# A two-layer state-space and feed-forward kernel: first unit by one in-projection matmul and VectorE taps, its softplus and copies per channel half

## The chip, the cores and the metric

One Trainium2 chip, one of its cores. The metric is the device time of one execution in microseconds (us). The engines of the core are named as in the profile: PE (TensorE, matmuls; PEld is its weight loads), DVE (VectorE), ACT (ScalarE), POOL (GpSimd) and SP (SyncE, which only issues DMAs here). Each has its own instruction queue and works through it in order; they wait for each other by semaphores.

## What is computed

Four batches of 256 tokens. `x` is 4 x 256 x 256, the context `ctx` 4 x 256 x 128. Two layers. In each, a selective state-space model runs over the context; its output, gated by a normalised `x`, is added to `x`; then a feed-forward part follows (layer 0: gated with 1024 hidden units; layer 1: eight experts of 176, two chosen by token). All is fp32. The state-space part, per layer:

```python
x = einsum('bld,ed->bel', ctx, in_proj_w)               # 256 channels
xc = causal depthwise conv of 4 taps over x              # conv_w
u = silu(xc + conv_b)
dt_lo, Bm, Cm = split(x_proj_w @ u)                      # 8, 16, 16 rows
delta = softplus(dt_proj_w @ dt_lo + dt_proj_b)
state = state * exp(delta * A) + (delta * u) * B_t       # over 256 tokens, 16 states a channel
y = sum over states of state * C_t
y = (y + D * u) * silu(z)
```

## The kernel before

**Tiling.** The 256 channels are two halves of 128 (`HV`), a half has four groups of 32 channels (`NG`). A *block* is one group's 32 channels times 4 states on 128 partitions, with 4 states x 256 tokens along the free axis (1024 columns). A *pass* is a layer and a batch, 8 blocks: blocks 0 to 3 are the first half's groups, 4 to 7 the second's. There are nine passes in `ORDER`, the last batch's second layer being split into two halves of tokens (`FIRST`, `SECOND`): 72 blocks. `UNITS` are the groups of batches for which convolution, projections and softplus are done together: unit 0 is layer 0 batch 0, unit 1 layer 0 batch 1, unit 2 layer 1 batches 0 and 1, and so on.

**A block.** SP copies `val` (delta and delta times u) into `spread` so that the 32 channels of a group stand on all four quarters of the partitions (`fill`, L554), four DMAs a group, 16 a pass. B and C rows go through memory (`store_bc`) and come back broadcast over the partitions as `bcrep` (`load_rep`, four DMAs). ACT makes the decays in PSUM (`decay`, four Exp of 256), POOL the product delta u times B (`times_b`), DVE the scan (`scan`), DVE or POOL the product with C (`times_c`, by the table `C_ON_POOL`), and PE sums the states (`sum_half`).

**A unit.** PE folds the taps into the in-projection: `scale_taps` (DVE) multiplies the weights by each tap, and `conv` runs four shifted matmuls a half. ACT applies Silu (unit 0 and 1) or Tanh and Copy, with DVE finishing (`conv_u`). `project_x` and `project_dt` follow on PE, then softplus as max(v, 0) + log(1 + exp(-|v|)) with a correction of the rounding: Abs, Exp, Ln on ACT and the steps "lost", "log", "delta", "delta_u" of `val_chain` on DVE (unit 0) or POOL (the others), both halves at once.

**Gates.** silu(normalised x) is made by groups of `GATES`: statistics on DVE, four small steps on POOL (`power`), and on ACT `gate_silu`, two Silu a batch between two loads of activation tables.

**Order.** The order of every engine's queue is written out in the table `SLOT`: each step has a slot number, each block eight slots, and `schedule` sorts the steps into slots; every engine walks through the slots and issues its own steps. So all that an engine does stands in one fixed sequence, and moving a step means changing its number. Before the loop PE opens the accumulators with two matmuls of zeros (L732), ACT loads the first batch's context and weights, and SP issues the other loads; the taps are ahead of all others.

The order around the first scan on ACT, before (a number behind a name is the unit, pass or block): conv_silu 0, keep_x 0, dt_abs 0, dt_exp 0, dt_ln 0, gate_silu of batches 0 and 1, conv_silu 1, seed_y 0, gate_silu of batches 2 and 3, conv_silu 2, decay 0, keep_x 1, dt_abs 1, decay 1.

## Time and profile before

| | us |
|---|---|
| median of 3 runs | 367.1 (366.01 to 370.63) |
| profiled execution | 371.45 |
| its span in the trace | 368.6 |
| PE busy | 322.0 (87%) |
| DVE busy | 287.1 (78%) |
| POOL busy | 273.8 (74%) |
| ACT busy | 262.2 (71%) |

The profile is one execution, recorded by the hardware. Times in its views count from the span's start. A busy time says nothing of what an engine waits for; the timeline gives in brackets the idle time before an instruction and what ended it. PE's fp32 matmul stands as two records, so "x16" under PE is eight matmuls. The DMA issues (SPq) are the time that the queue takes to issue, not the transfer.

### The profile page before, as it was taken

What the parts mean: (1) busy time and instruction counts of PE and PEld (TensorE: products, weight loads), DVE (VectorE), ACT (ScalarE), POOL (GpSimd) and SP (SyncE); (2) the same over time, 40 slices, a digit from 0 to 9 for tenths busy, and PEclk for the clock granted to TensorE, in tenths of its full rate; (3) what the DMA queues carried; (4) which work ended last, traced back from release to release, by engine and by line L of the source; (5) the groups of instructions that cost most, each with busy time, mean ns of one, the idle gap of its engine ahead of it and who ended that gap; (6) DMA issues with size and microseconds to landing.
All of it is one profiled execution on the core that took longest, in us unless ns stands there. A gap on an engine that the chain in (4) does not pass through costs nothing.

```text
span 368.6 us, 5571 instructions
## 1 busy us (share of the span) xinstructions
PE 322.0 (87%) x1700; PEld 217.1 (59%) x1700; DVE 287.1 (78%) x402; ACT 262.2 (71%) x561; POOL 273.8 (74%) x212
## 2 busy tenths in 40 slices
PE   3877498649988989599889999999999999999996
PEld 2642143237666647345664667778877756776765
DVE  1170998899989979869998789989999779966130
ACT  2499998877756989868765889854687786743271
POOL 0117999999999999789974999999999467331211
PEclk9989599858999999889989999999999999999999
DMA  7369756963874530018332530078230114000000
GB/s 227 115 159 227 307 110 152 318 259 98 193 145 108 121 106 17 1 33 196 87 86 57 122 102 15 2 167 153 54 76 11 29 30 115 2 15 17 0 14 14
DMA packets 33437, 37.42 MB, mean 102 GB/s; under 512 B 3288, under 2 KB 31896, under 8 KB 32640
## 3 DMA queue, kind: packets, MB, share of 16 engines
q1 hardware_dynamic: 33120, 36.81, 38.7%
q10 hardware_dynamic: 288, 0.26, 0.3%
q8 instruction: 13, 0.21, 0.3%
q14 instruction: 16, 0.13, 0.1%
HBM read 18.97 MB, written 1.31 MB: 55 GB/s over the span
## 4 chain that ended last, share of the span: by engine, by line
PE 23%; POOL 19%; issue 8%; DVE 4%; ACT 4%; POOLq 0%; ACTq 0%; DVEq 0%
POOL ring L1184 9%; PE gen L696 8%; PE gen L727 4%; POOL ring L1197 4%; PE hp L696 3%; POOL hid L1204 3%; PE yps L645 2%; PE gen L716 2%; DVE ring L993 1%; ACT upc L921 1%; ACT hp L847 1%; POOL rstd L1213 1%; POOL val L508 1%; POOL val L503 1%; POOL val L518 1%
## 5 line engine op out<-in xcount | busy, mean ns | idle before, releaser
L1184 POOL TENSOR_TENSOR ring<-spread,bcrep 128x1024 f32<-128x1024 f32 (+2 forms) x72 | 151.4, 2118 | 4.5 <-DMA spread<-val 3.7
L847 ACT ACTIVATE hp<-spread,par 128x256 f32<-128x256 f32 (+2 forms) x288 | 115.5, 443 | 25.0 <-DVE ring L1000 16.3
L993 DVE TENSOR_TENSOR_SCAN hp<-hp,ring 128x1024 f32<-128x1024 f32 (+2 forms) x53 | 104.3, 1968 | 3.5 <-POOL ring L1184 2.0
L696 PE MATMUL gen<-w,xnt 128*128 128x352 f32 x216 | 74.1, 484 | 6.5 <-ACT upc L921 4.1
L1204 POOL TENSOR_TENSOR hid<-th,upc 128x352 f32<-128x352 f32 (+1 forms) x25 | 26.2, 1052 | 47.5 <-ACT upc L921 27.8
L696 PEld LDWEIGHTS gen<-w,xnt 128*128 128x128 f32 x216 | 39.7, 195 | 32.1 <-ACT upc L921 6.2
L1000 DVE TENSOR_TENSOR ring<-hp,bcrep 128x1024 f32<-128x1024 f32 (+1 forms) x53 | 56.0, 1057 | 0.8
L993 DVE TENSOR_TENSOR_SCAN ring<-hp,ring 128x1024 f32<-128x1024 f32 x19 | 43.3, 2282 | 3.9 <-ACT hp L847 3.9
L1197 POOL TENSOR_TENSOR ring<-ring,bcrep 128x1024 f32<-128x1024 f32 x19 | 44.7, 2356 | 0.0
L613 PE MATMUL gen<-ctxt,hid 128*128 128x512 f32 (+1 forms) x64 | 31.7, 658 | 12.9 <-DVE hid L1123 7.7
L727 PE MATMUL gen<-w,hid 128*128 128x256 f32 x176 | 39.9, 381 | 0.1
L645 PE MATMUL yps<-ring,par 128*32 128x256 f32 (+1 forms) x576 | 34.4, 382 | 2.4 <-POOL ring L1197 1.7
L727 PEld LDWEIGHTS gen<-w,hid 128*128 128x128 f32 x176 | 32.7, 190 | 6.3 <-ACT hid L931 1.0
L691 PE MATMUL gen<-xnt,wg 128*128 128x256 f32 x128 | 31.8, 400 | 1.8 <-ACT xnt L891 1.8
L691 PE MATMUL gen<-xnt,wu 128*128 128x256 f32 x128 | 31.1, 392 | 1.1 <-DVE th L1057 1.1
L613 PEld LDWEIGHTS gen<-ctxt,hid 128*128 128x128 f32 x64 | 15.1, 243 | 28.2 <-issue 27.1
L716 PE MATMUL gen<-wd,hid 128*128 128x256 f32 x128 | 28.9, 381 | 1.6 <-POOL hid L1204 0.8
L645 PEld LDWEIGHTS yps<-ring,par 128*32 128x32 f32 x576 | 18.5, 116 | 18.8 <-issue 13.5
L1057 DVE SCALAR_TENSOR_TENSOR th<-th,gen 128x352 f32<-128x352 f32 (+1 forms) x41 | 23.5, 577 | 7.2 <-ACT th L906 6.8
L691 PEld LDWEIGHTS gen<-xnt,wg 128*128 128x128 f32 x128 | 24.8, 199 | 7.1 <-ACT xnt L891 2.7
L691 PEld LDWEIGHTS gen<-xnt,wu 128*128 128x128 f32 x128 | 24.6, 196 | 7.3 <-issue 2.4
L906 ACT ACTIVATE th<-gen 128x352 f32<-128x352 f32 (+1 forms) x41 | 20.6, 507 | 11.3 <-PE gen L696 7.9
(118 smaller groups left out, 399.3 us busy)
## 6 DMA issues: line engine op xcount, KB each, us to landing
spread<-val SPq DMA_DIRECT2D x112, 128.0 KB, 2.3
bcrep<-bc_rows SPq DMA_DIRECT2D x32, 256.0 KB, 6.5
w<-w_t SPq DMA_DIRECT2D x3, 1408.0 KB, 8.7
spread<-val SPq DMA_DIRECT2D x32, 64.0 KB, 2.0
xs<-x SPq DMA_DIRECT2D x2, 512.0 KB, 7.5
wg<-w_gate_t SPq DMA_DIRECT2D x1, 1024.0 KB, 5.1
wu<-w_up_t SPq DMA_DIRECT2D x1, 1024.0 KB, 6.9
wd<-w_down_t SPq DMA_DIRECT2D x1, 1024.0 KB, 9.0
```

The costliest lines, as they stand in the source:

```text
L613: last = nc.tensor.matmul(ps[:, 0:L * nb], wconv[:, lay * HV + h, k, :], ctxt[:, b0:b0 + nb, k:k + L], start=(k == 0), stop=(k == DC - 1))
L645: last = nc.tensor.matmul(yps[GC * g:GC * (g + 1), h, 0:k], sely, states(ring[:, (NG * n + g) % NR], p, k)[:, m, :], start=False, stop=(m ...
L691: last = nc.tensor.matmul(ps[:, a * L:(a + 1) * L], w[:, k, (2 * j + a) * P:(2 * j + a + 1) * P], tokens(p)[:, k, :], start=(k == 0), stop ...
L696: last = nc.tensor.matmul(ps[:, 0:EC], tokens(p)[:, k, i * P:(i + 1) * P], w[:, k, EC * c:EC * (c + 1)], start=(k == 0), stop=(k == KX - 1))
L716: last = nc.tensor.matmul(ps[:, t * DX:(t + 1) * DX], hid[:, p % 2, k, t * P:(t + 1) * P], wd[:, k, :], start=(k == 0), stop=(k == HID // ...
L727: last = nc.tensor.matmul(ps[:, 0:DX], hidt[t][:, k, :], w2[:, k, :], start=(k == 0), stop=(k == NK - 1))
L847: ins = nc.scalar.activation(states(hp[k % 2][:], p, n)[:, m, :], spread[:, g, 0, h, 0:n], ACT.Exp, scale=aneg[:, a:a + 1])
L993: nc.vector.tensor_tensor_scan(by_b if c_on_pool(k) else tile, tile, by_b, 0.0, ALU.mult, ALU.add)\
L1000: nc.vector.tensor_tensor(states(ring[:, k % NR], p, step_of(p)), states(hp[k % 2][:], p, n)[:, :, n - step_of(p):n], rows_bc(p, 1), ALU.m ...
L1184: ins = nc.gpsimd.tensor_tensor(to, spread[:, g, 1, h, 0:n].unsqueeze(1).to_broadcast([P, NM, n]), rows_bc(p, 0), ALU.mult)
L1197: nc.gpsimd.tensor_tensor(tile, tile, rows_bc(p, 1), ALU.mult)\
L1204: nc.gpsimd.tensor_tensor(hidden_cols(p, j), buffer(th, first_group(p) + j, p), buffer(upc, pool_groups(p, j) - 1, p), ALU.mult).then_inc( ...
```

## The change

- **First unit.** `conv` of unit 0 is one matmul a half with the plain in-projection; DVE applies the four taps (`conv_taps`), ACT reads their result for Silu. Unit 1 goes by Tanh like the later ones (`BY_TANH`).
- **Dummy matmuls.** PE runs 8 matmuls of ones ahead of the first convolution (`keep_warm`), 8 more and the opening of the sums behind it.
- **Loads.** SP issues in_proj, the first part of the parameters and dt_proj, waits for in_proj, and then issues x, the rest of the parameters, the taps and the rest. The second half of x is issued after `load_rep(1)`.
- **Softplus by halves.** For unit 0 Abs, Exp, Ln run per half on one table set, DVE's chain is `make_pos`, `make_lost`, `make_delta` per half, and the copies are `first_fill(h, g)`: 16 DMAs of half the size for each half of the channels. The rest of that half's semaphores are new (`spread_half`).
- **First B and C rows.** POOL issues them (`load_first_rep`), four DMAs for B and four for C. The first product with B is DVE's (`first_product`).
- **Unit 1's** four `val_chain` steps are DVE's instead of POOL's.
- **Feed-forward weights** `wg`, `wu`, `wd` are issued right behind the second half's copies, ahead of `load_rep(1)`.
- **Gate groups**: that of batches 2 and 3 of layer 0 (passes 4 and 5) stands fourth instead of second. A gate group's statistics, `power` and `gate_silu` go with it.
- **Tables.** Three hidden products leave POOL for DVE (one of pass 0, two of pass 8), and the product with C of block 53. All slot numbers are new.

The order on ACT after: conv_silu 0, keep_x 0, Exp of A, first_abs, first_exp, first_ln of half 0, first_abs, first_exp of half 1, conv_silu 1, first_ln of half 1, keep_x 1, gate_silu of batches 0 and 1, conv_silu 2, dt_abs 1, decay 0, keep_x 2, decay 1. On DVE: conv_taps, gate_stats, scale_taps 0, make_a, first_pos, first_lost, first_delta of half 0, scale_taps 1, conv_u and gate_aggr, first_pos, first_lost of half 1, first_product, first_delta of half 1, conv_u 2, scan 0.

```diff
-GATES = ((0, 1), (4, 5), (2,), (3,), (6,), (FIRST,))
+GATES = ((0, 1), (2,), (3,), (4, 5), (6,), (FIRST,))
-HIDDEN_ON_POOL = ((0, 0, 1, 1),
+HIDDEN_ON_POOL = ((0, 0, 1, 0),
...
-                  (0, 0, 1, 1))
+                  (0, 0, 0, 0))
...
-             (1, 0, 0, 0, 1, 1, 1, 0),
+             (1, 0, 0, 0, 1, 0, 1, 0),
...
-BY_TANH = {2, 3, 4}
+BY_TANH = {1, 2, 3, 4}
...
         def _(sync):
+            sync.dma_start(inp[:, 0:HV], in_proj_t[:, 0:HV]).then_inc(in_proj, 16)
+            sync.dma_start(par[:, 0:NPAR0], params[:, 0:NPAR0]).then_inc(in_par, 16)
+            sync.dma_start(dtp[:], dt_proj_t).then_inc(in_dtp, 16)
+            sync.wait_ge(in_proj, 16)
+            sync.dma_start(xs[:, 0:2 * TT], x[:, 0:2 * TT]).then_inc(in_x[0], 16)
+            sync.dma_start(par[:, NPAR0:], params[:, NPAR0:]).then_inc(in_par1, 16)
             for h in range(HV):
                 sync.dma_start(taps[:, h], conv_w[0:1, h].to_broadcast([P, DC, P])).then_inc(in_taps[h], 16)
...
+            def first_fill(h, g):
+                sync.wait_ge(first_du, 2 * (h + 1))
+                for i in range(NM):
+                    sync.dma_start(spread[GC * i:GC * (i + 1), g, :, h, :], val[GC * g:GC * (g + 1), :, h, 0:L])\
+                        .then_inc((spread_in, spread_half)[h][g], 16)
+
+            store_bc(0)
+            for g in range(NG):
+                first_fill(0, g)
+            store_bc(1)
+            for g in range(NG):
+                first_fill(1, g)
+            sync.dma_start(wg[:], w_gate_t).then_inc(in_ffn, 16)
+            sync.dma_start(wu[:], w_up_t).then_inc(in_ffn, 16)
+            sync.dma_start(wd[:], w_down_t).then_inc(in_ffn, 16)
+            load_rep(1)
+            sync.dma_start(xs[:, 2 * TT:], x[:, 2 * TT:]).then_inc(in_x[1], 16)
...
+            def keep_warm(n):
+                pe.wait_ge(first_ones, 1)
+                for _ in range(n):
+                    nc.tensor.matmul(yps[:, 0, :], ones[:, 0:P], ones[:], start=True, stop=True)
...
             def conv(i, h):
                 lay, b0, nb = UNITS[i]
+                if i == 0:
+                    pe.wait_ge(in_ctx0, 16)
+                    pe.wait_ge(in_proj, 16)
+                    ps = claim(("conv", i, h))
+                    done(nc.tensor.matmul(ps[:, 0:L], inp[:, h, :], ctxt[:, 0, DC - 1:], start=True, stop=True),
+                         ("conv", i, h))
+                    return
...
+            keep_warm(8)
             for slot in SLOTS:
...
                         conv(p, *at)
+                        if (p, *at) == (0, HV - 1):
+                            keep_warm(8)
+                            open_sums()
...
+            def conv_taps(h):
+                ps = full(dve, ("conv", 0, h))
+                dve.wait_ge(in_par, 16)
+                t = th[:, h, 0, :]
+                nc.vector.tensor_scalar(t, ps[:, 0:L], cw0[:, h, DC - 1:DC], None, ALU.mult).then_inc(taps_step, 1)
+                for d in range(1, DC):
+                    dve.wait_ge(taps_step, (DC - 1) * h + d)
+                    ins = nc.vector.scalar_tensor_tensor(out=t[:, d:], in0=ps[:, 0:L - d], scalar=cw0[:, h, DC - 1 - d:DC - d],
+                                                         in1=t[:, d:], op0=ALU.mult, op1=ALU.add)
...
+            def make_lost(h):
+                dve.wait_ge(first_exp, h + 1)
+                more, e = val[:, 1, h, 0:L], mag[:, h, 0:L]
+                nc.vector.tensor_scalar(more, e, 1.0, -1.0, ALU.add, ALU.add).then_inc(first_lost_step, 1)
...
+            def first_product():
+                dve.wait_ge(spread_in[0], 16 * NM)
+                dve.wait_ge(first_rep[0], 16 * NM)
+                nc.vector.tensor_tensor(ring[:, 0], spread[:, 0, 1, 0, :].unsqueeze(1).to_broadcast([P, NM, L]),
+                                        rows_bc(0, 0), ALU.mult).then_inc(first_times_b, 1)
...
+            def load_first_rep(q):
+                pool.wait_ge(bc_stored, 16)
+                for i in range(NM):
+                    src = bc_rows[0, :, 0:L].rearrange("(q m i) l -> i q m l", q=2, i=NM)[i:i + 1, q]
+                    pool.dma_start(bcrep[GC * i:GC * (i + 1), 0, q], src.to_broadcast([GC, NM, L]))\
+                        .then_inc(first_rep[q], 16)
```

## Rows read from the trace of the kernel before

**Rows 1.** The page, part 1: busy us (share of the span) x instructions.

```profile
PE 322.0 (87%) x1700; PEld 217.1 (59%) x1700; DVE 287.1 (78%) x402; ACT 262.2 (71%) x561; POOL 273.8 (74%) x212
```

**Rows 2.** Busy time by stage: PE, PEld, DVE, ACT, POOL; granted clock, DMA share, GB/s.

```profile
30.00:40.00 10.00, 5.08 (x14) 2.09 (x12) 3.36 (x3) 9.13 (x20) 9.93 (x5) 0.86 0.96 292
...
80.00:100.00 20.00, 20.00 (x124) 15.37 (x128) 19.49 (x16) 15.53 (x32) 19.28 (x10) 0.87 0.55 132
...
240.00:260.00 20.00, 19.95 (x119) 16.43 (x118) 18.09 (x20) 9.54 (x23) 19.84 (x14) 1.00 0.75 158
...
320.00:340.00 20.00, 20.00 (x137) 14.96 (x139) 13.75 (x32) 9.13 (x27) 6.07 (x12) 1.00 0.05 15
```

**Rows 3.** Timeline of the opening, PE and SP: start, length, engine, line, operation.

```profile
1.10 2.07 PE L732 MATMUL yps<-zeros 128*128 128x256 f32 x4 [1.10 <-POOL zeros L1221]
...
8.23 6.25 PE L613 MATMUL gen<-ctxt,hid 128*128 128x256 f32 x16 [5.06 <-DVE hid L1123]
...
15.09 1.03 PE L624 MATMUL gen<-u,par 128*40 128x256 f32 x4 [0.61 <-issue]
...
17.79 3.72 PE L613 MATMUL hp<-ctxt,hid 128*128 128x256 f32 x16
...
18.22 1.81 SPq L552 DMA_DIRECT2D bcrep<-bc_rows  x4
...
23.31 10.75 SPq L563 DMA_DIRECT2D spread<-val  x16
...
24.13 5.12 PE L613 MATMUL gen<-ctxt,hid 128*128 128x512 f32 x8 [2.62 <-DVE hid L1123]
...
30.17 3.70 PE L613 MATMUL gen<-ctxt,hid 128*128 128x512 f32 x8
```

**Rows 4.** The same timeline, ACT.

```profile
16.30 0.38 ACT L784 ACTIVATE xdbl<-gen 40x256 f32<-40x256 f32 x1
...
28.49 2.07 ACT L872 ACTIVATE sz<-xs,shift,rstd 128x256 f32<-128x256 f32 x4
```

**Rows 5.** Groups by form, DVE, 8 to 24 us: busy, mean ns of one.

```profile
L500 DVE TENSOR_SCALAR pos<-hp,par 128x256 f32<-128x256 f32 x2 | 0.9, 476 | 0.0
...
L508 DVE TENSOR_TENSOR val<-val 128x512 f32<-128x512 f32 x1 | 0.7, 694 | 0.1
```

**Rows 6.** DMA issues up to 36 us: KB each, us from issue to landing.

```profile
spread<-val SPq DMA_DIRECT2D x16, 128.0 KB, 3.5
...
bcrep<-bc_rows SPq DMA_DIRECT2D x4, 256.0 KB, 6.4
...
hid<-in_proj_t ACTq DMA_DIRECT2D x1, 128.0 KB, 6.2
```

**Rows 7.** One microsecond of the opening, as in rows 2.

```profile
24.00:25.00 1.00, 0.87 (x1) 0.50 (x2) 1.00 (x3) 0.98 (x2) 0.00 (x0) 0.50 0.82 158
```

**Rows 8.** Timeline of DVE around the first ten scans.

```profile
37.12 2.29 DVE L993 TENSOR_TENSOR_SCAN ring<-hp,ring 128x1024 f32<-128x1024 f32 x1 [3.12 <-ACT hp L847]
...
63.27 2.30 DVE L993 TENSOR_TENSOR_SCAN hp<-hp,ring 128x1024 f32<-128x1024 f32 x1 [0.92 <-POOL ring L1184]
...
74.53 0.30 DVE L1027 BATCH_NORM_AGGREGATE mv<-bns 128x2 f32<-128x6 f32 x2
```

**Rows 9.** Timeline of ACT around a gate group in the middle.

```profile
155.73 1.28 ACT L872 ACT_TABLE_LOAD   x1
...
163.21 0.88 ACT L847 ACTIVATE hp<-spread,par 128x256 f32<-128x256 f32 x2
```

**Rows 10.** Groups by form, POOL, 24 to 60 us: one of unit 1's four steps.

```profile
L503 POOL TENSOR_TENSOR val<-mag,val 128x512 f32<-128x512 f32 x1 | 1.3, 1282 | 0.0
```

**Rows 11.** Timeline of POOL at another gate group.

```profile
185.33 0.71 POOL L1213 TENSOR_TENSOR rstd<-ve,half 128x2 f32<-128x2 f32 x1
```

**Rows 12.** Timeline of the end.

```profile
358.72 0.71 ACT L921 ACTIVATE upc<-hp,wtok 128x176 f32<-128x176 f32 x2
...
359.57 0.93 POOL L1204 TENSOR_TENSOR hid<-th,upc 128x352 f32<-128x352 f32 x1 [0.23 <-ACT upc L921]
```

363 lines of the change are left out of this document (217 added, 146 removed), and 16 rows, old and new, of tables (C_ON_POOL, SLOT).

## The prediction

> **What bounds the kernel now.** I read the page first [rows 1]: no engine is free, PE is busy for 322.0 us (87% of the span), DVE, POOL and ACT for 287.1, 273.8 and 262.2. Such shares are averages, so the busy time by stage came next [rows 2]. In 30 to 40 us DVE works 3.36 of 10 us; from 80 to 100 DVE has 19.49 and POOL 19.28 of 20; from 240 to 260 POOL has 19.84 and PE 19.95; from 320 to 340 PE alone is full (20.00) and POOL has 6.07. So there are four stages: an opening in which everybody waits for the first scan, a stage paced by DVE and POOL, one by POOL and PE, and an end paced by PE. A microsecond saved in the opening reaches the end only if the next stages move with it.
>
> Then the timeline of the opening [rows 3 to 5]. The first scan starts at 37.12 [rows 8], and DVE waits for ACT there. ACT's queue holds the decays of block 0 behind the first unit's softplus, two gate groups and the convolution of unit 2; and PE's convolutions of unit 2 run to 33.87 [rows 3]. So the spread copies (issued from 23.31 on) are early enough; ACT's queue and PE's conv of unit 2 end last.
>
> **The change, part by part.**
>
> *Loads.* The first convolution needs only 0.36 MB ahead of it (in_proj 128 KB, ctx 128, a first part of params 92, dt_proj 16) instead of the taps too. In_proj took 6.2 us to land among all the others [rows 6]; issued at 0.74 it lands by 6.9 at the latest. The taps and xs come behind it but are wanted only at 11.6 and later.
>
> *Convolution of unit 0.* Sixteen matmuls of 256 columns (8.23 to 14.48) become four. In front stand 8 warm-up matmuls, 16 instructions. Price from two sides: the 16 instructions at 17.79 took 3.72 us, the 4 at 1.10 took 2.07 (16: 8.3) [rows 3]. The nearest row is the opening convolution itself, 16 instructions out of an idle PE: 6.25. So warm-up ends at 1.10 + 6.25 = 7.35, and the two matmuls (0.47 each) at 8.3. The granted clock column reads 1.00 there, yet equal work took 6.25 and then 3.72; I go by the durations.
>
> *Taps on VectorE.* No row has them. Nearest: a 256-wide tensor_scalar out of PSUM, 0.476, and for the three others the 256-wide two-input form, about 0.41 (half to two thirds of the 512-wide 0.694, so 0.35 to 0.46) [rows 5]. A half is 0.476 + 3 x 0.41 + gaps = 1.85: DVE ends the halves at 9.75 and 11.6. A 256-wide ACT step is about 0.5 (four took 2.07 [rows 4]), so Silu of the second half ends at 12.1. Meanwhile PE runs 8 + 2 further dummy matmuls: 20 instructions at 3.72/16 = 4.65, to 12.95; they, and not the taps, release project_x. With its 1.03 that ends at 14.0, and the copy at 14.55, against 16.68 [rows 3, 4]: 2.1 us earlier. If all dummies ran at the price of 1.10, project_x would start at 20.6 (rival C).
>
> *Softplus by halves.* From 14.55: project_dt 0.55 for the first half, Abs, Exp, Ln of 256 at 0.45 to 0.5 each, DVE's chain of pos, lost, delta at 0.3 to 0.45 each, behind gate_stats, one scale_taps and make_a, which fit before 15.2. First half done at 18.0, against 23.31 for both before. The 16 copies of a half keep SP for 10.75 us as before [rows 3], if a 64 KB issue costs what a 128 KB one costs; so the first half leaves SP at 28.7, the second at 39. Blocks 4 to 7 want it only 14 us after the first scan. One row group's copy lands 3.5 after issue [rows 6]: about 24, and times_b of block 0 is now DVE's.
>
> *POOL's own copies.* Eight bcrep issues go to POOL's queue; four kept SP for 1.81, and began 1.54 after the copy that they follow [rows 3, 4], so here at 16.4 with the store's issue. No row shows a DMA issued there. Bounds: SP's 0.45, and 2.3, about twice POOL's 1.28 for 512 columns [rows 10]. At 1 us, nearer to SP's, the first four are issued by 20.5 and land, with at most the 6.4 of [rows 6], by 27. Free as long as they land before 29, when conv_u of unit 2, queued on DVE behind this product, is due. The second half's delta stands behind it too, but SP cannot take its copies before 28.7.
> The Trainium skill (SBUF — State Buffer, SBUF: two separate sides) warns that a POOL-issued DMA is starved of descriptors while VectorE holds the port that the two share, and advises another queue; no row here shows it. By its figures, some 0.6 us alone against 3.1 beside such work, my estimate is 12.4 us for four issues in place of 4.
>
> *ACT.* After the copy at 14.55: Exp of A 0.26, five softplus steps to 17.4, a table load 1.28 (its size in [rows 9]), Tanh and Copy of both halves of unit 1 (1.8), a load, the last Ln, keep_x, to 22.6; one gate group with its two loads (1.28 + 2.07 + 1.28) to 27.25. The gate group of batches 2 and 3, at 28.49 [rows 4], is moved into the middle.
>
> *PE.* Conv of unit 1 (3.72) ends at 19.4, project_x 1 waits for DVE until 21.0 and ends at 22.05. Conv of unit 2 is 2 x 3.70 at the full clock: 29.45. The half clock threatens: from 24 us on the granted clock was 0.50 (1.2 of 2.4 GHz) after PE had been idle from 21.5 to 24.1, and the same 8 instructions took 5.12 instead of 3.70 [rows 3, 7]. Here the pause is 1.6; I take the full clock, and 1.4 more as the other bound. Then ACT: Tanh and Copy 1.35, dt_abs 0.95, decays 1.7; first scan at **33.5**, 3.6 us earlier (2.2 at the other bound).
>
> *What DVE must do next.* Unit 1's four val steps move from POOL, 1.28 each [rows 10], to DVE, 0.69 each: 2.8 us between scans 3 and 5, where DVE has no gap. So scan 8 starts at 63.27 - 3.6 + 2.8 = 62.5, a gain of 0.8. But the chain into the feed-forward part of pass 0 (aggregate at 74.53, [rows 8]) hangs on scan 7, its product on POOL and the half sum, and between 63.27 and 74.74 DVE holds only two scans: there, waiting gives back. Kept of the opening: 0.8 to 3.6, taken **2.2**.
>
> *Small moves.* One hidden product of pass 0 leaves POOL (1.28, +0.69 DVE) in the stage where POOL is full; the moved gate group puts four small POOL steps there again, the longest 0.71 [rows 11], some 1.3 in all. These I let cancel. The C product of block 53 leaves POOL (about 2.4, twice the 512-wide rows less a fixed part) for DVE (about 1.3): 0 to 1.1, taken 0.3. In the last pass two hidden products go from POOL to DVE: the chain before the last turn, Copy from 358.72 and POOL to 360.50 [rows 12], becomes one DVE step on the same slices, which I put at the Copy's 0.71; it ends near 359.45: **1.0**. The feed-forward weights, issued at 39 to 40.5 instead of right after the 16 copies at 34.1, are first read near 75, 34 us later: hidden, unless the transfers of those 34 us no longer fit. bcrep of pass 1 goes behind them and is wanted at 57.
>
> *Sum.* The profiled execution took 371.45 (span 368.6, the rest outside it): 371.45 - 2.2 - 0.3 - 1.0 = 367.95. It is 4.35 above the median of the runs, so against 367.1 the same 3.5 us give **363.6**.
>
> **Rivals.**
>
> A, the forecast: 363.6, own range 361 to 366. Chance 0.50.
>
> B, POOL paces on: the opening's whole 3.6 is kept, and POOL's relief of 1.28 and 2.4 comes through, with the tail 1.0: 8.3 us, 358.8. For it: 19.84 of 20 us on POOL in [rows 2]; against it: DVE is as full at 80 to 100 and gets the work. Chance 0.20.
>
> C, the dummies hold PE at the slow price: project_x at 20.6, 7.65 later than forecast, the first scan at 41.1, 4 us after today's; from the kept 2.2 it takes 7.65, with tail and block 53 the kernel is 4.1 us slower: 371.2. It decides against the change once project_x starts after 16.5 (forecast 12.95 plus the 3.5 of the sum). Against: the same instructions sped up within 6 us of work. Chance 0.06.
>
> D, POOL's copies land late: at 2.3 each four issues end at 25.6, and plus 6.4 they land at 32, 3 us past the limit of 29; the gain shrinks to 0.5: 366.6. For it: DVE has work throughout the stretch; against it: the limit leaves 2 us. Chance 0.06.
>
> E, the moved gate group stalls the middle. Before, a gate group of two activations stood at 155.73, right behind a decay, and the next decay started at 163.21 [rows 9]: 7.5 us. With four activations (1.04 more), less a normal pitch of 3.3 (eight scans in 63.27 - 37.12), that is a stall of 5.2, against 3.5 gained: 1.7 slower, 368.8. It decides above 3.5. For: keep_h and decays stand behind it in ACT's queue, at a stage in which PE and POOL are full. Against: the next decays may already be done ahead. Chance 0.18; in its upper part, with still longer waits, the loss may reach 2%.
>
> **How the numbers follow.** About 2%, 7.3 us, is what a measurement of this kernel can tell from no change: below 359.8 counts as faster, above 374.4 as slower. Faster: B, which lies only just beyond the bound, about 0.18 with the edge of A. Slower: the upper ends of C and E, 0.06. Same: 0.76. The range reaches from half way into B to C: 357.5 to 370.5; A's own is 361 to 366.
>
> **What the profile would show.** Right if project_x starts at 12.9, the first copies of val at 18, the first scan near 33.5, scan 8 near 62.5, and the last turn 1 us after the last gate matmul. Wrong if conv of unit 2 runs at clock 0.50, if POOL's DMA steps take over 2 us each, if DVE waits for POOL's product or the spread ahead of block 4, or if decays part by over 7 us around the gate group of batches 2 and 3, near 200 us.

## The result, and the profile after

The changed kernel takes 373.05 us (median of four runs, 372.32 to 373.97) against 368.87 for the kernel before, measured beside it (366.01 to 371.03): a ratio of 1.0133, with a 95% interval of 1.0087 to 1.0179. It is 1.3% slower: within the 2% that the prediction counted as no change, and outside its range (357.5 to 370.5). The runs of the kernel before spread over 5 us whenever they are taken, and the spread goes with TensorE's mean granted clock: of 85 executions measured beside these kernels, the 25 with 0.962 to 0.967 have spans of 363.9 to 365.8 us, the 9 with 0.949 of 368.1 to 368.7. The execution behind its profile (371.45 us, clock 0.949) lies at the upper end, that behind the changed kernel's (0.954) at its median, so differences below go by the medians where the end is meant, and by the profiles where a place in the run is meant.

The page after, first part (busy time, share of the span, instructions), to be read beside [rows 1]:

```profile
span 371.2 us, 5679 instructions
PE 321.6 (87%) x1720; PEld 219.4 (59%) x1720; DVE 300.8 (81%) x430; ACT 262.1 (71%) x560; POOL 266.8 (72%) x210
```

PE's work is unchanged, DVE has 13.7 us more, POOL 7.0 less. The timeline of the opening (start, duration, engine, line, operation, how many, idle time before it and what ended it), the rows that answer to [rows 3, 4]:

```profile
1.11 5.33 PE L643 MATMUL yps<-ones 128*128 128x256 f32 x16 [1.11 <-POOL ones L1360]
6.28 1.03 PE L657 MATMUL gen<-ctxt,hid 128*128 128x256 f32 x4
6.91 0.48 DVE L1207 TENSOR_SCALAR th<-gen,par 128x256 f32<-128x256 f32 x1 [6.02 <-PE gen L657]
7.43 1.51 DVE L1210 SCALAR_TENSOR_TENSOR th<-gen,par,th 128x255 f32<-128x255 f32 x3
11.55 1.06 PE L681 MATMUL gen<-u,par 128*40 128x256 f32 x4
14.92 2.41 POOL L1357 DMA_DIRECT2D bcrep<-bc_rows  x4 [13.76 <-DMA bc_rows<-xdbl]
17.21 11.03 SPq L592 DMA_DIRECT2D spread<-val  x16
20.71 6.71 PE L667 MATMUL gen<-ctxt,hid 128*128 128x512 f32 x15
31.55 2.29 DVE L1068 TENSOR_TENSOR_SCAN ring<-hp,ring 128x1024 f32<-128x1024 f32 x1 [1.53 <-ACT hp L909]
```

The opening does what the change says, and more than the prediction gave it: project_x starts at 11.55 where the kernel before had 15.09, the first copies of val are issued at 17.21 where it had 23.31, and the first scan starts at 31.55, 5.6 us earlier than in [rows 8]. (Each is one execution. In the ten profiles below that keep this opening, with x early or without, the first scan starts at 31.6 to 33.0; in the two that keep the old one, at 36.2.) Eight scans later all of that is gone. The rows around scan 8, on five queues:

```profile
39.13 0.59 SPq L601 DMA_DIRECT2D wg<-w_gate_t  x1
40.27 0.43 SPq L603 DMA_DIRECT2D wd<-w_down_t  x1
40.74 2.46 SPq L576 DMA_DIRECT2D bcrep<-bc_rows  x4
43.24 2.46 SPq L605 DMA_DIRECT2D xs<-x  x1
50.68 12.79 SPq L586 DMA_DIRECT2D spread<-val  x16
61.94 2.34 POOL L1314 TENSOR_TENSOR ring<-spread,bcrep 128x1024 f32<-128x1024 f32 x1 [5.91 <-DMA spread<-val]
61.96 0.87 ACT L909 ACTIVATE hp<-spread,par 128x256 f32<-128x256 f32 x2 [6.67 <-DMA spread<-val]
64.25 2.35 POOL L1329 TENSOR_TENSOR ring<-ring,bcrep 128x1024 f32<-128x1024 f32 x1
64.89 2.30 DVE L1068 TENSOR_TENSOR_SCAN hp<-hp,ring 128x1024 f32<-128x1024 f32 x1 [4.03 <-ACT hp L909]
79.54 3.64 PE L749 MATMUL gen<-xnt,wg 128*128 128x256 f32 x8 [0.69 <-ACT xnt L953]
```

SP issues the weights, pass 1's B and C rows (`bcrep`) and the second half of x (`xs`, 0.5 MB) between 39 and 46 us, and then the 16 copies of pass 1. POOL and ACT wait 5.9 and 6.7 us for those copies, DVE 4.0 us behind ACT. Scan 8 starts at 64.89, 1.6 us *later* than before, and the first feed-forward matmul at 79.54, where the kernel before had 79.75. So at 80 us the opening's gain has become 0.2 us, or nothing against the two other profiles of the old opening, which have that matmul at 79.2. From there to the end of the span the changed kernel takes 291.7 us and the kernel before 288.9. That makes two questions: where 5.4 us went between the first scan and the first feed-forward matmul, and why the rest takes 2.8 us longer.

### The profile page after: what moved, and what is told of

The parts are those of the page before. It is cut to its first block and busy times, and to the rows that moved or that the text cites. A ratio compares the mean times of both kernels' runs of the same rounds, so it can differ in the third digit from the quotient of the medians.

```text
span 371.2 us, 5679 instructions
## 1 busy us (share of the span) xinstructions
PE 321.6 (87%) x1720; PEld 219.4 (59%) x1720; DVE 300.8 (81%) x430; ACT 262.1 (71%) x560; POOL 266.8 (72%) x210
## 3 DMA queue, kind: packets, MB, share of 16 engines
q0 software_dynamic: 384, 1.05, 1.5%
## 5 line engine op out<-in xcount | busy, mean ns | idle before, releaser
L1314 POOL TENSOR_TENSOR ring<-spread,bcrep 128x1024 f32<-128x1024 f32 (+2 forms) x71 | 149.6, 2125 | 12.2 <-DMA spread<-val 12.1
L1068 DVE TENSOR_TENSOR_SCAN hp<-hp,ring 128x1024 f32<-128x1024 f32 (+2 forms) x54 | 106.6, 1975 | 9.4 <-ACT hp L909 7.5
L754 PEld LDWEIGHTS gen<-w,xnt 128*128 128x128 f32 x220 | 40.9, 196 | 30.6 <-ACT upc L983 5.9
L1329 POOL TENSOR_TENSOR ring<-ring,bcrep 128x1024 f32<-128x1024 f32 x18 | 42.6, 2366 | 6.3 <-DVE ring L1068 6.2
L1336 POOL TENSOR_TENSOR hid<-th,upc 128x352 f32<-128x352 f32 (+1 forms) x22 | 23.2, 1060 | 32.5 <-ACT upc L983 31.7
L1068 DVE TENSOR_TENSOR_SCAN ring<-hp,ring 128x1024 f32<-128x1024 f32 x18 | 41.1, 2282 | 2.8 <-ACT hp L909 2.0
L704 PE MATMUL yps<-ring,par 128*32 128x256 f32 (+1 forms) x576 | 33.1, 372 | 7.0 <-POOL ring L1329 5.0
L968 ACT ACTIVATE th<-gen 128x352 f32<-128x352 f32 (+1 forms) x43 | 21.8, 508 | 21.6 <-PE gen L754 12.0
L749 PE MATMUL gen<-xnt,wg 128*128 128x256 f32 x128 | 32.9, 411 | 2.5 <-ACT xnt L953 1.4
L749 PE MATMUL gen<-xnt,wu 128*128 128x256 f32 x128 | 30.4, 386 | 0.0
L667 PE MATMUL gen<-ctxt,hid 128*128 128x512 f32 x48 | 23.3, 637 | 7.0 <-ACT pos L885 5.2
L774 PEld LDWEIGHTS gen<-wd,hid 128*128 128x128 f32 x128 | 23.9, 190 | 4.5 <-DVE xs L1121 1.0
## 6 DMA issues: line engine op xcount, KB each, us to landing
xs<-x SPq DMA_DIRECT2D x2, 512.0 KB, 10.3
```

What stands on the lines that cost most here:

```text
L667: last = nc.tensor.matmul(ps[:, 0:L * nb], wconv[:, lay * HV + h, k, :], ctxt[:, b0:b0 + nb, k:k + L], start=(k == 0), stop=(k == DC - 1))
L704: last = nc.tensor.matmul(yps[GC * g:GC * (g + 1), h, 0:k], sely, states(ring[:, (NG * n + g) % NR], p, k)[:, m, :], start=False, stop=(m ...
L749: last = nc.tensor.matmul(ps[:, a * L:(a + 1) * L], w[:, k, (2 * j + a) * P:(2 * j + a + 1) * P], tokens(p)[:, k, :], start=(k == 0), stop ...
L754: last = nc.tensor.matmul(ps[:, 0:EC], tokens(p)[:, k, i * P:(i + 1) * P], w[:, k, EC * c:EC * (c + 1)], start=(k == 0), stop=(k == KX - 1))
L774: last = nc.tensor.matmul(ps[:, t * DX:(t + 1) * DX], hid[:, p % 2, k, t * P:(t + 1) * P], wd[:, k, :], start=(k == 0), stop=(k == HID // ...
L1068: nc.vector.tensor_tensor_scan(by_b if c_on_pool(k) else tile, tile, by_b, 0.0, ALU.mult, ALU.add)\
```

## A measure for the second question

Take a stretch from the first feed-forward matmul to the end of the span, cut it into windows of 5 us, and in each multiply PE's busy time by the granted clock. The sum is PE's work at full speed; the remainder of the stretch is time that PE lost, to waiting or to the half clock. The table has this for every kernel that ran (times in us; ratio to the kernel before with its 95% interval; scan and matmul times from the profiles).

| kernel | median, ratio | scan 0 | scan 8 | first ff matmul | from it to the end | PE's work | lost |
|---|---|---|---|---|---|---|---|
| before | 368.8 to 369.4 | 37.1 | 63.3 | 79.8 | 288.9 | 261.9 | 26.9 |
| changed | 373.05, 1.0133 (1.0087 to 1.0179) | 31.6 | 64.9 | 79.5 | 291.7 | 262.3 | 29.3 |
| weights early | 378.3, 1.0263 (1.0185 to 1.0341) | 40.7 | 70.8 | 85.3 | 290.8 | 262.4 | 28.4 |
| unit 1's chain on POOL, first try | 373.7, 1.0135 (1.0081 to 1.0189) | 32.4 | 67.2 | 81.8 | 290.6 | 262.3 | 28.2 |
| old end | 376.5, 1.0223 (1.0165 to 1.0281) | 32.7 | 65.1 | 79.8 | 293.6 | 263.0 | 30.5 |
| before, weights later | 368.9, 1.0004 (0.9969 to 1.0038) | 36.2 | 62.7 | 79.2 | 287.1 | 262.0 | 25.1 |
| x early | 370.7, 1.0067 (1.0028 to 1.0106) | 32.2 | 61.7 | 76.4 | 292.1 | 262.2 | 29.9 |
| C of block 7 first | 372.4, 1.0104 (1.0047 to 1.0162) | 32.9 | 67.0 | 80.1 | 290.5 | 262.0 | 28.5 |
| old order after the opening | 387.8, 1.0523 (1.0466 to 1.0581) | 47.3 | 77.3 | 91.8 | 294.0 | 261.1 | 32.9 |
| x early, gates back | 385.3, 1.0464 (1.0409 to 1.0519) | 47.6 | 77.6 | 91.8 | 291.9 | 262.2 | 29.7 |
| x early, down later | 372.0, 1.0102 (1.0037 to 1.0167) | 32.4 | 62.0 | 76.6 | 293.2 | 261.5 | 31.6 |
| x early, add before scan 9 | 369.7, 1.0028 (1.0000 to 1.0056) | 33.0 | 62.4 | 75.4 | 292.8 | 261.5 | 31.3 |
| before, gate group moved | 377.5, 1.0271 (1.0203 to 1.0340) | 36.5 | 62.5 | 77.4 | 296.1 | 262.8 | 33.3 |
| before, tail on DVE | 368.6, 1.0011 (0.9978 to 1.0044) | 36.2 | 62.7 | 79.2 | 288.5 | 261.7 | 26.9 |
| x early, gates back and well placed | 374.9, 1.0167 (1.0089 to 1.0244) | 38.7 | 68.1 | 82.5 | 290.7 | 262.4 | 28.3 |
| x early, chain on POOL | 369.8, 1.0027 (0.9989 to 1.0065) | 31.6 | 60.9 | 75.4 | 292.0 | 262.3 | 29.7 |
| four edits | 369.4, 1.0024 (0.9988 to 1.0061) | 32.4 | 62.9 | 74.5 | 292.3 | 261.9 | 30.4 |
| four edits, tanh earlier | 370.9, 1.0037 (1.0008 to 1.0067) | 32.4 | 62.9 | 74.5 | 294.4 | 262.3 | 32.1 |
| the same, C of block 7 back | 371.2, 1.0045 (1.0015 to 1.0075) | 32.4 | 61.2 | 74.3 | 295.1 | 261.8 | 33.3 |

PE's work behind its first feed-forward matmul is 261.1 to 263.0 us in every one of them, whatever was moved. So the end of this kernel is the start of that matmul, plus 262 us, plus what PE loses. This is arithmetic on the profiles, and not yet a cause, but it says what an experiment has to move.

What PE loses has two parts. These are the windows of that stretch in the kernel before, the changed kernel and the run with x early (from:to, length, PE's busy time, then the other engines; the third number from the end is the granted clock):

```profile
79.75:368.60 288.85, 269.05 (x1520) 190.94 (x1520) 236.52 (x340) 200.50 (x449) 220.80 (x169) 0.97 0.30 71
79.54:371.20 291.66, 268.22 (x1520) 191.48 (x1520) 242.64 (x354) 204.29 (x452) 219.79 (x170) 0.98 0.32 70
76.35:368.40 292.05, 270.03 (x1520) 192.42 (x1520) 242.62 (x354) 203.98 (x452) 219.56 (x170) 0.97 0.32 70
```

The length less PE's busy time is what PE waited: 19.8, 23.4 and 22.0 us. The rest of the last column, 7.1, 5.9 and 7.9 us, is work at the half clock (granted clock 0.50). In two more kernels that keep the old order behind the opening (the weights later, the tail on DVE) PE waits 19.6 and 19.8 us, but the half clock takes 5.5 and 7.1. So the waits go with the order, while the half clock differs by 1.6 us between executions of nearly the same order, and a difference of 1 to 2 us in the last column alone shows little.

## Experiments on the first loss

**Weights early.** If the jam at 39 to 46 us is the weights', they can go out in the opening.

```diff
+            sync.dma_start(xs[:, 2 * TT:], x[:, 2 * TT:]).then_inc(in_x[1], 16)
+            (the three loads of wg, wu, wd)          # here: end of the opening's loads
             ...
-            (the same four loads, behind the second half's copies)
```

> The changed kernel with one edit: the feed-forward weights (three transfers of 1 MB) and the second half of x (0.5 MB) are put on SP's queue as the last loads of the opening, ahead of the first store of B and C, and no longer behind the second half's copies. Theory 1 (the time goes where 4.5 MB of weights, pass 1's rows and x leave back to back at 39 to 46 us just ahead of pass 1's copies): the copies of pass 1 land in 2 to 3 us instead of 4.3 to 8.6, scan 8 starts at 57 to 60 us instead of 64.9, at most 3 us of the opening's gain is lost to the transfers that now run beside it, and the end comes 3 to 6 us earlier: 367 to 370 us. Theory 3 (the new order of the last two passes costs it): scan 8 may start earlier, but from scan 48 on everything stands where it stood, and the end stays at 371 to 374 us. Theory 2 (unit 1's chain, now on VectorE): scans 4 to 8 keep their lag, 372 to 374 us.

It is slower by 2.6%, but for a reason of its own: the 3.5 MB (DMA busy all through 10 to 20 us, 414 GB/s) stand ahead of the small store of B and C, and POOL can issue its first copy of the rows at 23.74 instead of 14.92. The first scan comes at 40.73. What was asked is answered all the same: from scan 7 to scan 8 it now takes 3.17 us, against 7.28 in the changed kernel. With the transfers gone from 39 to 46, the stall ahead of scan 8 is gone.

**Only x early.** Which of the transfers makes the stall?

```diff
             sync.dma_start(inp[:, HV:], in_proj_t[:, HV:]).then_inc(in_taps1, 16)
+            sync.dma_start(xs[:, 2 * TT:], x[:, 2 * TT:]).then_inc(in_x[1], 16)
             ...
             load_rep(1)
-            sync.dma_start(xs[:, 2 * TT:], x[:, 2 * TT:]).then_inc(in_x[1], 16)
```

> The changed kernel with one edit: the second half of x (0.5 MB, 16.3 us from issue to landing in the changed kernel) goes back to the end of the opening's loads; the weights stay where the change put them. Theory 1a (x is what holds up pass 1's copies): scan 8 starts at 60 to 62 us instead of 64.9, the first feed-forward matmul at 75 to 77 instead of 79.5, and the end comes 2 to 4 us earlier, 369 to 371 us. Theory 1b (the weights and pass 1's rows do it): scan 8 within 1 us of 64.9, the end at 372 to 374 us. Theory 3 (the later order sets the end): scan 8 and the first feed-forward matmul may come earlier, the end not.

The rows of this kernel that answer to those above:

```profile
40.68 2.60 SPq L577 DMA_DIRECT2D bcrep<-bc_rows  x4
50.97 10.45 SPq L587 DMA_DIRECT2D spread<-val  x16
58.77 0.87 ACT L909 ACTIVATE hp<-spread,par 128x256 f32<-128x256 f32 x2 [3.19 <-DMA spread<-val]
61.71 2.30 DVE L1068 TENSOR_TENSOR_SCAN hp<-hp,ring 128x1024 f32<-128x1024 f32 x1 [0.55 <-ACT hp L909]
76.35 3.78 PE L749 MATMUL gen<-xnt,wg 128*128 128x256 f32 x8 [0.69 <-ACT xnt L953]
```

The first copy is issued 0.3 us later, at 50.97, but ACT gets it 3.2 us earlier; scan 8 starts at 61.71 and the first feed-forward matmul at 76.35, both 3.2 us earlier, and 2.8 us of it is left at the last scan. The median falls by 2.4 us. So the half of x was what held up scan 8, though the weights still go out at 39 us here. The views of the DMAs (size of one, median us from issue to landing), the first two rows from 38 to 62 us in the changed kernel, the third with x early, the last from 38 to 70 us in the kernel before:

```profile
xs<-x SPq DMA_DIRECT2D x1, 512.0 KB, 16.3
spread<-val SPq DMA_DIRECT2D x14, 128.0 KB, 6.0
spread<-val SPq DMA_DIRECT2D x16, 128.0 KB, 4.4
spread<-val SPq DMA_DIRECT2D x16, 128.0 KB, 2.3
```

In the changed kernel the DMA engines were busy throughout from 48 to 56 us (share 0.90 to 1.05) and moved 147 to 223 GB/s; at that rate x's 512 KB are 2.4 to 3.6 us (an estimate from these numbers), and it cost 3.2. The weights and pass 1's rows are not free either: with x early the copies still take 4.4 us to land, where the kernel before has 2.3, and ACT still waits 3.19 us for them. But DVE then waits only 0.55 us for ACT, so that what is left can have held up scan 8 by no more than that.

**The kernel before with the weights later.**

```diff
-    (weights right behind the 16 copies of pass 0)
+    (weights behind store_bc(1), ahead of load_rep(1))
```

> The kernel before with one edit: the three feed-forward weights are issued behind the second store of B and C, at about 44.5 us instead of 34.1, and so right ahead of pass 1's rows and copies, as in the changed kernel. Theory 1: pass 1's copies land in 4 us or more instead of 2.3, scan 8 starts 2 to 6 us later than at 63.3, and the end comes 2 to 5 us later, 369 to 373 us where the kernel before has 366 to 370. Theory 3: scan 8 may move, the end does not, within 1 us of the kernel before.

The premise was wrong: the store of unit 1's rows had not been late of itself but had landed late behind the weights (8.0 us), and with the order turned round the weights went out at 35.79, not at 44.5, and pass 1's rows right behind them, at 37.21. Scan 8 and the end are those of the kernel before. It does not test what it was meant to; it adds that weights and rows back to back, without x, hold nothing up when pass 1's copies follow 16 us later (landing 2.3 us).

**Unit 1's chain.** The change moved its four steps (lost, log, delta, delta_u) from POOL to DVE.

```diff
-                    elif kind in ("lost", "log", "delta", "delta_u") and p == 1:   # DVE
+                    (on POOL again)
-    "lost": (31, ...  "log": (34, ...  "delta": (35, ...  "delta_u": (37, ...
+    "lost": (31, ...  "log": (32, ...  "delta": (32, ...  "delta_u": (32, ...
```

> The changed kernel with unit 1's chain (lost, log, delta, delta_u) back on GpSimd, just ahead of its product 8. Theory 2 (those four operations, 2.8 us more on VectorE between scans 3 and 6, set the lag there): scan 4 comes 1 to 2 us earlier, the end 1 to 3 us earlier, 370 to 372 us. Theory 1 (the transfers): pass 1's copies still land late or later, since the chain runs no faster on GpSimd; the end stays at 372 to 375 us. Theory 3 (the order of the end): unchanged, 372 to 374 us.

Counted from scan 0, scans 5 to 7 came 2.7 us earlier than in the changed kernel, but on POOL the chain stood behind the product with C of block 5, which waits for scan 5; delta_u ended near 59.6, and scan 8 moved to 67.16. With x early, and the chain ahead of that product (slots 25 to 27), where POOL had waited 6.2 us for scan 5:

> The run with x early, with unit 1's chain on GpSimd, ahead of its product with C of block 5, where GpSimd waited 6.2 us for scan 5. Theory 2 (the chain on VectorE holds up scans 3 to 7 and with them the first feed-forward matmul): scan 7 starts 2 to 4 us earlier than at 57.9; pass 1's copies are issued 1 to 2 us later, scan 8 and the first feed-forward matmul come 0 to 2 us earlier than at 61.7 and 76.35, the end likewise. Rival (the chain is hidden behind the copies of pass 1, which wait for it on either engine): scan 7 earlier, scan 8, the first feed-forward matmul and the end within 0.5 us.

Scan 7 starts 2.9 us earlier than with x early alone (2.3 from scan 0 on), scan 8 and the first feed-forward matmul 0.9 and 1.0 us earlier, the last scan 1.1. The chain on DVE costs about 2.3 us of scans, nearly the 2.8 that the prediction had; most of that is then spent waiting for pass 1's copies (DVE waits 2.65 us for ACT ahead of scan 8). The median, 369.75, is 0.9 below x early alone, and its interval overlaps.

One row of the changed kernel in that place was not foreseen (timeline of DVE, the chain's steps among scans):

```profile
43.44 1.83 DVE L524 TENSOR_TENSOR val<-mag,val 128x512 f32<-128x512 f32 x1
47.40 0.67 DVE L529 TENSOR_TENSOR val<-val 128x512 f32<-128x512 f32 x1
48.10 0.69 DVE L535 TENSOR_TENSOR val<-val,pos 128x512 f32<-128x512 f32 x1
49.84 0.68 DVE L539 TENSOR_TENSOR val<-val,u 128x512 f32<-128x512 f32 x1
```

The same shape takes 0.67 to 0.69 while POOL is idle, and 1.83 beside POOL's products.

**C of block 7.** In the changed kernel POOL takes the product with C of block 7 at 64.25, behind product 8 and so behind the late copies, though scan 7 is done at 59.9; pass 0's last half sum on PE waits for it.

```diff
-    "c_pool": (-6, 5, 5, 5, 5, 28, 28, 54, 54, ...
+    "c_pool": (-6, 5, 5, 5, 5, 28, 28, 32, 54, ...
```

> The changed kernel with one slot number changed: on GpSimd the product with C of block 7 stands ahead of the product with B of block 8 (slot 32 instead of 54). In the changed kernel it ran at 64.25, behind product 8, which waited for pass 1's copies until 61.94, though scan 7 was done at 59.9. Theory 4 (what counts is the first feed-forward matmul, and that hangs on the product with C of block 7): first feed-forward matmul 1 to 2.5 us earlier, at 77 to 78.5 us, and the end 1 to 2.5 us earlier, 370.5 to 372 us, though scan 8 starts no earlier. If the scans set the end: the end within 1 us of the changed kernel or later.

The product ran at 62.22 and PE's half sum at 64.83 instead of 66.73, but VectorE's gating then waited behind scan 8 (PE lost 2.96 us there), and the first feed-forward matmul came at 80.06. Counted from scan 0, which was 1.3 us later here, that is 0.8 us earlier; the end moved by as little. A miss: the wait went to the next queue.

**First matmul or scans?**

```diff
-    "add_y": (73, ...  "ffn_stats": (73, ...  "ffn_aggr": (74, ...  "ffn_norm": (81, ...  "keep_xt": (85, ...
+    "add_y": (71, ...  "ffn_stats": (71, ...  "ffn_aggr": (71, ...  "ffn_norm": (73, ...  "keep_xt": (77, ...
```

> The run with x early, with VectorE's addition and statistics of pass 0 put ahead of scan 9 instead of behind it, and ACT's normalization and copy ahead of the decays of block 12. Theory 4 (the end hangs on when the first feed-forward matmul starts, not on the scans): that matmul starts 1.5 to 2.5 us earlier than at 76.35, scan 9 and all after it up to 3 us later, and the end comes 1 to 2.5 us earlier than with x early alone. Rival (the scans set the end): the end comes 2 to 3 us later.

Scan 9 starts 3.3 us later than with x early alone (70.87), the first feed-forward matmul 0.9 earlier (75.44), and the end of the span is 0.2 us earlier, the median 1.0. Scans 9 to 18 are 1.3 to 3.3 us late, and by scan 29 they lead again. So that delay of the scans cost nothing; that the 0.9 us of the matmul reach the end is less sure, as PE then lost 2.04 us at its second gate group.

## Experiments on the rest of the run

**The gate group that moved.** The prediction's case E. Alone in the kernel before:

```diff
-GATES = ((0, 1), (4, 5), (2,), (3,), (6,), (FIRST,))
+GATES = ((0, 1), (2,), (3,), (4, 5), (6,), (FIRST,))
     (its statistics at slot 237, its silu at 260, the others unmoved)
```

> The kernel before with one part of the change: the gate group of passes 4 and 5 moved from the opening to the places that the change gave it (slots 237 to 260), the other groups as before. The prediction's case E (the moved group stalls the middle by over 3.5 us): the first scan comes 2 to 4 us earlier, as two table loads and four activations leave ACT's queue ahead of it, and the end comes later than in the kernel before by 1 us or more. If the group costs nothing there (x early with the old gate order took as long from the first feed-forward matmul to the end, 291.9 us, as without it, 292.05): the end comes 1 to 4 us earlier than in the kernel before.

The first feed-forward matmul comes 2.3 us earlier and the end 8.6 us later. Here is what it meets (ACT's timeline, then PE's):

```profile
174.59 1.28 ACT L872 ACT_TABLE_LOAD   x1
175.88 2.08 ACT L872 ACTIVATE sz<-xs,shift,rstd 128x256 f32<-128x256 f32 x4
177.97 1.28 ACT L874 ACT_TABLE_LOAD   x1
179.27 0.49 ACT L931 ACTIVATE hid<-gen 128x384 f32<-128x384 f32 x1
179.90 1.09 PE L707 MATMUL gen<-par,hid 128*128 128x128 f32 x4 [4.42 <-ACT hid L931]
```

ACT is away for 4.7 us; the copy of the transposed hidden values stands behind it, PE waits 4.42 us for that copy, and from scan 33 to scan 34 it takes 11.68 us, where the kernel before has 5.27. Case E's mechanism is shown, in the old order, and so is a price of its size: 4.4 us by PE's wait, 6.4 by the scans, where the prediction had 5.2. (The size owes something to luck: of the 7.5 us in [rows 9], ACT stood idle for 2.85 behind the gate group.) In the changed kernel the group runs at 177.02, with the same 4.7 us on ACT, but PE has other work there: no single wait of it is above 0.8 us from 169 us on.

What the group costs in the new order is asked by putting it back. A first try was placed badly:

> The kernel of the run with x early, with the gate groups in the old order besides: the group of passes 4 and 5 second, right behind the first, before scan 0, and the groups of passes 2 and 3 at the places that the changed kernel gave them; its third place (passes 4 and 5 at slot 237 to 260) falls free. Theory 3a (the moved gate group is what costs the later stretch): the end 1 to 3 us earlier than with x early alone. Theory 3b (it is the rest of the order): within 1 us of x early alone, or later by the 1 to 2 us that the four silu operations of the group take in the opening.

POOL's four small steps of the group stood at slot -26, behind products 4 and 5, which wait for the second half's copies; ACT's silu waited for them and the first decay for the silu: scan 0 at 47.6. From the first feed-forward matmul on, though, the stretch was 291.9 us, as without it (292.1). The run with the old order after the opening had the same fault:

```diff
     (x early; GATES of before; SLOT of before for passes 1 to 8, but not for
      convolutions, units 1 and 2, products and C products of blocks 0 to 15)
```

> The changed kernel's opening with the later order of the kernel before: slot numbers of the kernel before for all steps of passes 1 to 8 except convolutions, units 1 and 2 and the products up to block 15, the gate groups in the old order, and the second half of x loaded in the opening as it needs. Theory 3 (the later order costs the changed kernel 3 us or more between the first feed-forward matmul and the end: 291.7 us there against 288.9 and 287.1): that stretch takes 286 to 289 us and the end comes at 364 to 369 us. If the later order is not it: 370 us or more.

With its first matmul at 91.8 it took 294.0 us more, of which PE lost 13.3 in the first 40 us; an order made for other distances between the queues does not bring its own pace along. Then the group put behind product 0 (slots -69 and -68, silu at -27):

> The run with x early, with the gate group of passes 4 and 5 back in the opening: its statistics on VectorE and the four small steps on POOL right behind and ahead of the first two products, its four silu operations right behind the first group's two, so that they need no table load of their own (some 2.1 us on ACT ahead of scan 0). Theory 3a (the moved group is what costs the later stretch): from the first feed-forward matmul to the end 287 to 290 us instead of 292.0, that matmul up to 2 us later, the end 1 to 3 us earlier than with x early alone. Theory 3b (the rest of the order): that stretch stays at 291 to 293 us and the end comes 0 to 2 us later than with x early alone.

The stretch shrinks to 290.7 us, by 1.4, but the first matmul comes at 82.5, 6.2 us later: the group brings two table loads of its own (the step loads tables whoever stands beside it), a wait of 1.3 us for POOL, and its 2.08 us. And PE's waits in it do not shrink (22.6 us, against 22.0 with x early alone); the half clock does (5.7 against 7.9). So in the new order the moved group accounts for at most 1.4 us of the later stretch, by PE's waits for nothing, and it buys the opening far more than that.

**The end.** From scan 61 to scan 66 the changed kernel falls behind the kernel before by 6.0 us.

```diff
-    (slot numbers of the change for passes 7 and 8)
+    (those of before, products 56 to 60 excepted; last hidden products still on DVE)
```

> The changed kernel with the slot numbers of the kernel before for everything of passes 7 and 8, except that the products of blocks 56 to 60 keep their new slots and the last pass's hidden groups stay on VectorE. Theory 3 (the new order of the end, in which scans 61 to 66 fall 6 us behind the kernel before): the scans from 62 on stand within 2 us of those of the kernel before and the end comes 3 to 5 us earlier, 367 to 370 us. Theory 1 (the transfers at 39 to 46 us): the lag that is made by scan 8 is not touched; the end stays at 371 to 374 us.

It does not help: scan 66 stands at 321.69, the changed kernel's at 321.04, and the kernel is slower. Scans late in the run say little, as with the run above: in the changed kernel PE is busy 9.4 of 10 us or more from 310 to 330, and the matmuls that fill it come in another order.

**The tail.** The four hidden products of the last pass on DVE, alone in the kernel before:

```diff
-                  (0, 0, 1, 1))      # HIDDEN_ON_POOL, last pass
+                  (0, 0, 0, 0))
-    "hidden": (..., 750, 750, 796, 816)
+    "hidden": (..., 750, 750, 758, 760)
```

> The kernel before with one part of the change: the four hidden products of the last pass all on VectorE, the last two just ahead of the last sums (slots 758 and 760). The prediction put this at 1.0 us: the end at 0.7 to 1.5 us earlier than in the kernel before, ratio 0.996 to 0.998. If the end hangs on TensorE's matmuls alone: no change, 0.999 to 1.001.

From the start of the last gate matmuls to the end of the span it takes 11.0 us, against 11.3 in the kernel before; nothing that a median shows. In the changed kernel the same piece takes 10.3, since PE's last turns follow one another:

```profile
360.90 1.35 PE L754 MATMUL hp<-w,xnt 128*128 128x352 f32 x4
362.09 0.60 PE L765 MATMUL hp<-par,hid 128*128 128x128 f32 x4
363.11 0.55 PE L765 MATMUL hp<-par,hid 128*128 128x128 f32 x3
363.49 4.96 PE L785 MATMUL gen<-w,hid 128*128 128x256 f32 x22
```

The predicted 1.0 us is there; it needs the new order of the last slots with it, for with the old end (hidden products on DVE, the other slots of before) the piece takes 11.0 us too.

**A stall in the first 40 us.** There PE loses 8.5 us in the changed kernel (9.1 with x early) and 5.8 in the kernel before; 5.4, 4.1 and 3.2 us of this are waits. The largest single wait is that of pass 1's turn:

```profile
110.65 1.09 ACT L943 ACTIVATE xn<-xs,shift,rstd 128x256 f32<-128x256 f32 x2 [3.92 <-POOL shift L1350]
111.79 0.66 PE L724 MATMUL gen<-par,xn 128*128 128x128 f32 x4 [3.07 <-ACT xn L943]
```

In the old order the down projection of pass 0 stands there and fills the gap; in the new one it has already run. The wait is followed by half clock: with x early PE waits 2.36 us there, is busy for 1.95 of the 5 us from 105 to 110, and the granted clock from 110 to 115 is 0.50, where the kernel before has 1.00.

```diff
-    "down": (127, 129, ...   "add_down": (141, ...
+    "down": (133, 134, ...   "add_down": (145, ...
```

> The run with x early, with TensorE's down projection of pass 0 put behind the turn of pass 1's y (slots 133 and 134 instead of 127 and 129, the numbers of the kernel before; its addition at 145). In the changed kernel it comes ahead of that turn, and TensorE then has nothing to do while add, statistics, POOL's power and ACT's normalization of pass 1 run: it waits 2.36 us with x early, 3.07 in the changed kernel, where the kernel before waits less than 0.85. Theory 3c (the later order costs its part in such places): idle time of TensorE from 80 to 120 us falls by 1.5 to 3 us, and the end comes 1 to 2.5 us earlier than with x early alone (368 to 369.5). Rival (the order of passes 0 and 1 is taken up later by other waits): the wait is gone and the end stays within 0.5 us.

The wait is gone, and another takes its place a step earlier:

```profile
100.84 0.66 PE L714 MATMUL gen<-par,sz 128*128 128x128 f32 x4 [2.61 <-DVE sz L1094]
101.34 8.76 PE L774 MATMUL gen<-wd,hid 128*128 128x256 f32 x32
```

PE lost 8.3 us in the first 40, 0.8 less than with x early alone, and 1.6 more from 200 to 240 us behind the first matmul; both differences are half clock, for PE's waits are 4.4 us against 4.1 in the one stretch and 2.1 against 2.2 in the other. The median is 372.0. The rival was right.

**Four edits together, and one stall more.** x early, the addition ahead of scan 9, the chain on POOL, C of block 7 first:

> All that helped together: x early, VectorE's addition and statistics of pass 0 ahead of scan 9, unit 1's chain on GpSimd ahead of C of block 5, and C of block 7 on GpSimd ahead of product 8. If the first feed-forward matmul sets the end (theory 4): it starts at 71 to 74 us instead of 75.4, and the end comes at 366 to 368.5 us, below the kernel before. If the later order sets it: the matmul as early, the end at 369 to 371 us.

The first feed-forward matmul is at 74.5, 5.3 us earlier than in the kernel before, and the end is where that has it: 1.0024, interval 0.9988 to 1.0061. 30.4 us are lost behind that matmul instead of 26.9. Then ACT's tanh of pass 0's first two gate groups ahead of a logarithm with two table loads, for which PE had waited 2.15 us at 83.75:

```diff
-    "tanh": (92, 101, ...   "silu": (96, 107, ...
+    "tanh": (84, 93, ...    "silu": (89, 100, ...
```

> The run with all four edits together, with ACT's tanh of the first two gate groups of pass 0 ahead of unit 2's logarithm (slots 84 and 93) and VectorE's product behind each at slots 89 and 100. If time that TensorE loses behind the first feed-forward matmul is what the end costs: TensorE's wait of 2.15 us at 83.75 falls below 1 us, the time it loses in the first 40 us falls from 8.1 to 6 to 7 us, and the end comes 1 to 2 us earlier, 367.3 to 368.4 us, at or below the kernel before. Rival (the wait goes to another place, as when the down projection was moved): the end within 0.5 us of 369.35.

And the same with C of block 7 back behind product 8:

> The same kernel with the product with C of block 7 back behind product 8 on GpSimd. With x early and the chain on GpSimd it no longer waits there for late copies, so its place should cost or bring at most 1 us: scan 8 comes up to 2 us earlier, the first feed-forward matmul up to 1 us later, and the end is within 1 us of the run beside it.

The wait at 83.75 is gone and one of 2.87 us stands at 90.35, for VectorE's hidden product; 370.9 and 371.2 us. No version beat the kernel before.

How far x early mends the change is seen best between executions with the same mean granted clock (0.953 and 0.954): the kernel before has spans of 366.5 to 368.3 us there (43 executions), the changed kernel 371.2 and 371.3 (two), x early 367.1 to 368.5 (four). So at the same clock x early is about level with the kernel before. Its median is 1.7 us higher, and six of its ten executions have a clock of 0.940 to 0.949, where only 9 of 85 of the kernel before are below 0.95; why its clock is lower more often is not shown.

## Why the prediction was wrong

The base was low: 367.1 was the median of three runs, and beside the changed kernel it is 368.87. Of the 9.45 us between 363.6 and 373.05, 1.8 are in the base.

*The opening* was right in every step: first scan 5.6 us earlier in the two profiles, forecast 3.6, and 3.1 to 5.6 by all the profiles with either opening. The 16 warm-up instructions took 5.33 us (forecast 6.25), so project_x started at 11.55 (12.95); in the ten other profiles they took 5.12 to 6.67. The taps took 0.50 each (0.41), and mattered as little as said. Unit 2's convolution ran at the full clock, as taken: 15 of its 16 instructions in 6.71 us. That was a choice between two values that both occur. After a pause of 1.80 us its 16 instructions took 7.14 us here and 8.84 in the run with the addition ahead of scan 9 (granted clock 0.83 from 20 to 30 us); and the 5.12 us at the clock of 0.50 in [rows 3, 7] were 3.67 at 1.00 in both other profiles of the old opening, after the same pause of 2.6. So the execution that the prediction read had a late first scan, and the changed kernel's profile has an early one. Case C fell.

*POOL's copies*: 2.41 us for four issues, 0.6 each where I took 1; case D fell. The second four, issued from 21.16 on while DVE's first product ran from 21.48, took 2.25 us. The Trainium skill (SBUF — State Buffer, SBUF: two separate sides), by whose figures I had estimated 12.4 us for four, ties that cost to VectorE in a 2-port performance mode. No view here names the mode of an instruction, so these rows do not show that cost, and do not contradict it.

*Unit 1's chain* was right in size: 2.8 us forecast, 2.3 of scans shown by the run with the chain on POOL. Its four steps kept DVE for 3.9 us, since one of them took 1.83 beside POOL's products where I had 0.69.

**The step that failed first** is "The feed-forward weights ... hidden, unless the transfers of those 34 us no longer fit." With x early the weights are nearly hidden: DVE waits 0.55 us ahead of scan 8. But the diff moves a fourth load, the second half of x, from the opening to the place behind pass 1's rows, directly ahead of pass 1's copies, and I gave it no sentence and no price. It cost 3.2 us at scan 8 and 2.4 at the end. I asked what stands ahead of bcrep in SP's queue, and not what stands behind it. Without x, scan 8 starts at 61.7 (forecast 62.5), and the first feed-forward matmul gains 3.4 us, inside the 0.8 to 3.6 of the sum.

**The step that failed second** is the sign of everything behind that matmul: I forecast 1.3 us gained (block 53 and the tail), and it is 2.8 us lost (291.7 against 288.9), or 3.6 by PE's waits alone. With x early the two are 3.4 gained (2.8 against the other profiles of the old opening) and 3.2 lost (2.2 by the waits), so that the kernel still does not win. I held that "a microsecond saved in the opening reaches the end only if the next stages move with it" and let 2.2 through without asking PE. Case E named one cause of such a loss; its mechanism is shown in the old order (6.4 us), and in the new one it is at most 1.4 of the 3. The tail's 1.0 came, but the step that I had priced, DVE in place of Copy and POOL, gives 0.3 by itself; the rest is the order of PE's last turns. Block 53 no run takes alone. The rest is time that PE waits in more places than one: of the 2.2 us with x early, 1.3 are from 160 to 240 us behind the first matmul, in waits of at most 0.8 us that no experiment took on; 1.0 are in the first 40 us, 0.7 from 80 to 160, and from 40 to 80 it waits 0.6 less. I took away two waits of the first 40 us, and each time another came in its place. Which part of the new order makes them, and whether an order exists that keeps both gains, stays open. Case B, that POOL paces on, fell: POOL got lighter by 7.0 us and nothing went faster.
